# Two graph layers on a 4096 x 4096 matrix: row-ordered degree loads, 28 native blocks, beta on the diagonal

### What is the reference?

```python
# x: (4096, 128) f32    adj: (4096, 4096) f32, mostly zeros, with entries on the diagonal
# layer 0
A_hat = adj + I;  deg = sum(A_hat, axis=1);  d = where(deg > 0, rsqrt(deg), 0)
x = layernorm(x + ((d[:, None] * A_hat * d[None, :]) @ x) @ W.T + b)
# layer 1
scale = 1 / (sum(adj, axis=1) + beta)
agg = adj @ x + beta[:, None] * x
x = layernorm(x + (scale[:, None] * agg) @ kernel + bias)
```

### What was edited?

Panels are taken in ascending order. The first six panels get their degrees as before; those of panels 6 and 7 come from 16 additional 1 MB loads of the matrix in row order, each summed by one ScalarE activation with an accumulator. The blocks of columns 6 and 7 are then loaded once, late, and 13 blocks of the first six columns are loaded a second time. 28 blocks of layer 0 are native and 36 split. The low part of a block goes to a buffer beside its slot (one fp32r buffer per slot, `low_blocks`) instead of a ring of four halves; the slot is free again when TensorE has used the block, where it was free when the low part was made. The ring of high parts has 6 halves instead of 4. Layer 1 loads all its 64 blocks anew (the old one kept 8 of layer 0's), and is unrolled into the same list of uses as the end of layer 0. Beta is added to the diagonal of the block (J = I) by VectorE; the matmuls with the identity are gone. Shift (-mean x rstd) is computed by VectorE instead of GpSimd, and `positive` and `clamped` likewise.

```diff
-SLOTS = 12
-STAGING_SLOTS = 4
-RESULT_SLOTS = 3
-KEEP = [4] * 5 + [3, 3, 2]
-SPLIT = {(7, I) for I in range(8)} | {(6, I) for I in (1, 3, 5, 7)}
-NHI, NLO = 4, 4
+FROM_ROWS = 6
+SLOTS = 10
+STAGING_SLOTS = 3
+LATE_Y_SLOTS = 2
+EARLY_SLOTS = 2
+CHUNK_SLOTS = 3
+NHI = 6
+ROWS_BEHIND = 5
+RESIDUAL, STATS, MOMENTS, SHIFT = 4, 5, 6, 8
+STATS1, MOMENTS1, SHIFT1, NORMALISE1, STORE1, BIAS1 = 8, 10, 12, 13, 15, 14
+WHOLE = {(J, I) for J in range(5) for I in range(5) if (J, I) != (4, 4)} - {(4, I) for I in range(4)}
+WHOLE |= {(0, 5), (4, 4), (4, 2), (4, 0), (3, 5), (0, 7), (1, 7), (2, 7)}
+AGAIN = {(4, 0), (5, 0), (5, 1)} | {(J, I) for J in (6, 7) for I in range(5)}
+FILLS = {5: [(4, 6), (0, 7)], 4: [(5, 6), (1, 7)], 3: [(2, 7)], 2: [(3, 7)], 1: [(4, 7)], 0: [(5, 7)], 6: [], 7: []}
+ORDER = list(FILLS)
...
+    for t in range(FROM_ROWS + 1):
         first = list(range(min(2, t - 1))) if t > 1 else []
...
+        rest = [J for J in range(t) if J not in first] if t < FROM_ROWS else []
+        stages.append([Use(0, J, t) for J in first] + [Use(0, t - 1, I) for I in range(t - 1, -1, -1)] + [Use(0, J, t) for J in rest])
+    flow = [Use(0, 2, 6), Use(0, 3, 6)]
+    for e, I in enumerate(ORDER):
+        flow += [Use(0, J, i) for J, i in FILLS[I]] + [Use(0, 6, I), Use(0, 7, I)]
+        flow[-1].completes = e
+    for s in range(NP):
+        flow += [Use(1, J, s) for J in ORDER]
+        flow[-1].completes = NP + s
...
+    chunks = [Load(None, I, chunk=c) for I in range(FROM_ROWS, NP) for c in range(2 * T)]
+    for n, c in enumerate(chunks[:2 * T]):
+        row = out[FROM_ROWS - 2 + n // T]
+        row.insert(len(row) - 1 - 2 * (T - 1 - n % T), c)
+    chunks = chunks[2 * T:]
...
+    late = [Load(u.J, u.I, None, u) for u in stages[FROM_ROWS] + flow if u.layer == 1 or (u.J, u.I) not in here]
+    for n, c in enumerate(chunks):
+        late.insert(2 + 2 * n, c)
...
+            waits = {"whole": u.index + 1} if u.whole else {"half": 2 * u.index + 2}
...
+            def sum_chunk(l):
+
+                act.wait_ge(block_in[l.slot], l.arrived)
+                nc.scalar.activation(slot_of(l.slot), slot_of(l.slot), ACT.Copy,
+                                     accum_out=chunk_sum[:, l.I - FROM_ROWS, l.chunk % 2, l.chunk // 2:l.chunk // 2 + 1]).then_inc(chunks_done, 1)
...
-            def lo_half(q, h, slot, static):
-
-                vec.wait_ge(hi_ready, 2 * q + h + 1)
-                if not isinstance(q, int) or 2 * q + h >= NLO:
-                    vec.wait_ge(half_used, 2 * q + h - (NLO - 1))
...
+            def lo_use(u, h):
+
+                half = 2 * u.index + h
+                vec.wait_ge(hi_ready, half + 1)
+                here = slice(h * HALF, (h + 1) * HALF)
+                nc.vector.tensor_tensor(low_of(u.load.slot)[:, here], slot_of(u.load.slot)[:, here],
+                                        hi_a[:, half % NHI, :].bitcast(f32), ALU.subtract).then_inc(lo_ready, 1)
...
+            def late_diagonal(u):
+
+                own = diagonal(u.load.slot)
+                vec.wait_ge(block_in[u.load.slot], u.load.arrived)
+                if u.layer == 0:
+                    added = ident_wide
+                else:
+                    vec.wait_ge(beta_ready, u.I + 1)
+                    added = beta_diagonal[:, :].rearrange("p (k c) -> p k c", k=T)
+                nc.vector.tensor_tensor(own, own, added, ALU.add).then_inc(diagonal_ready, 1)
...
-                        for k in range(T):
-                            nc.tensor.matmul(acc[:, k * P:(k + 1) * P], self_f[:, k * F:(k + 1) * F], ident[:, :],
-                                             start=False, stop=False)
...
-            layer1_step(0, 0, first=True)
-            layer1_step(1, 1)
-            with pe.Fori(0, NP // 2 - 1) as r:
-                layer1_step(2 * r + 2, 0)
-                layer1_step(2 * r + 3, 1)
-            project(2 * NP - 1, projected(1), w1_sb, 1)
...
+            for n, u in enumerate(flow):
+                if u.layer == 0:
+                    layer0_block(u)
+                else:
+                    if u.I == 0:
+                        pe.wait_ge(proj_seen, 4)
+                        pe.wait_ge(x1_ready, ORDER.index(u.J) + 1)
+                    block_split(u, accumulator(u.I), hi_x[:, u.J, :], lo_x[:, u.J, :], u.J == ORDER[0], u.completes is not None)
+                if n >= 1 and flow[n - 1].completes is not None:
+                    project(flow[n - 1].completes)
+            project(2 * NP - 1)
```

More of the change, by code:

```diff
@@ L64, with __init__ @@
+WHOLE |= {(0, 5), (4, 4), (4, 2), (4, 0), (3, 5), (0, 7), (1, 7), (2, 7)}
+AGAIN = {(4, 0), (5, 0), (5, 1)} | {(J, I) for J in (6, 7) for I in range(5)}
+FILLS = {5: [(4, 6), (0, 7)], 4: [(5, 6), (1, 7)], 3: [(2, 7)], 2: [(3, 7)], 1: [(4, 7)], 0: [(5, 7)], 6: [], 7: []}
+ORDER = list(FILLS)
 class Use:
-    def __init__(self, J, I):
-        self.J, self.I, self.native = J, I, (J, I) not in SPLIT
+    def __init__(self, layer, J, I):
+        self.layer, self.J, self.I = layer, J, I
+        self.whole = layer == 0 and (J, I) in WHOLE
+        self.completes = None
@@ L71, with __init__, sequence @@
 class Load:
-    def __init__(self, J, I, degree_pos):
-        self.J, self.I, self.degree_pos = J, I, degree_pos
+    def __init__(self, J, I, degree_pos=None, use=None, chunk=None):
+        self.J, self.I, self.degree_pos, self.use, self.chunk = J, I, degree_pos, use, chunk
         self.waits = {}
-def layer0_uses():
+def sequence():
     stages = []
-    for t in range(LAST):
+    for t in range(FROM_ROWS + 1):
         first = list(range(min(2, t - 1))) if t > 1 else []
[L88 to L104, removed]
@@ L125, in place_blocks @@
 def place_blocks():
[L127 to L131, removed]
+    stages, flow = sequence()
+    load_stages = transfers(stages, flow)
+    uses = [u for st in stages for u in st] + flow
+    whole = split = 0
     for n, u in enumerate(uses):
         u.position = n
-        if u.native:
-            u.index, native = native, native + 1
+        if u.whole:
+            u.index, whole = whole, whole + 1
@@ L136, in place_blocks @@
         else:
             u.index, split = split, split + 1
[L139 to L159, removed]
+    loads = [l for st in load_stages for l in st]
@@ new lines, in place_blocks @@
+    for l in loads:
+        if l.use:
+            l.use.load = l
+    staging_end = next(u.position for u in uses if not u.whole) - SPLIT_AHEAD
+    late_y_end = next(u.position for u in uses if u.J == Y_LATE) - LATE_Y_AHEAD
+    first_done = next(u.position for u in flow if u.completes == 0)
+    ends = [len(uses) + 1] * SLOTS + [staging_end] * STAGING_SLOTS + [late_y_end] * LATE_Y_SLOTS + [first_done] * EARLY_SLOTS
+    until = dict(enumerate(ends))
+    free = [(s, {}) for s in sorted(until, key=until.get)]
@@ L160, in place_blocks @@
+    dropped, position, chunks = [], 0, 0
+    taken = dict.fromkeys(until, 0)
+    for n, l in enumerate(loads):
+        last = l.use.position if l.use else position
         while True:
-            fits = [f for f in free if last_use < until[f[0]]]
+            fits = [f for f in free if last < until[f[0]]]
             if fits:
                 break
-            if dropped and dropped[0].degree_pos >= 1:
-                d = dropped.pop(0)
-                free.append((d.slot, {"degrees": degree_count(d.I, d.degree_pos)}))
+            if dropped and ("degrees" in dropped[0][1] or len(dropped) >= CHUNK_SLOTS or chunks == 2 * T * (NP - FROM_ROWS)):
+                free.append(dropped.pop(0))
@@ L167, in place_blocks @@
                 continue
-            u = queue[position]
-            b = held[(u.J, u.I)]
-            u.load = b
+            u = uses[position]
+            b = u.load
             position += 1
[L172 to L176, removed]
+            waits = {"whole": u.index + 1} if u.whole else {"half": 2 * u.index + 2}
@@ L185, in place_blocks, with last_reads, two_gnn_layers @@
         l.arrived = 16 * taken[l.slot]
[L186 to L198, removed]
+        if l.chunk is not None:
+            chunks += 1
+            l.index = chunks
+            dropped.append((l.slot, {"chunks": chunks}))
+        elif l.use is None:
+            dropped.insert(next((i for i, d in enumerate(dropped) if "chunks" in d[1]), len(dropped)),
+                           (l.slot, {"degrees": degree_count(l.I, l.degree_pos)}))
+    def last_reads(first, count, end):
+        here = [l for l in loads if first <= l.slot < first + count]
+        return {"whole": sum(u.whole for u in uses[:end]), "half": 2 * sum(not u.whole for u in uses[:end]),
+                "degrees": max(degree_count(l.I, l.degree_pos) for l in here if l.degree_pos is not None),
+                "chunks": max([l.index for l in here if l.chunk is not None], default=0)}
+    return (stages, flow, load_stages, last_reads(SLOTS, STAGING_SLOTS, staging_end),
+            last_reads(SLOTS + STAGING_SLOTS, LATE_Y_SLOTS, late_y_end))
```

(212 more changed lines are left out.)

509 lines of the change are left out of this document (182 added, 327 removed).

### What does the profiler show before the change?

How to read it: one execution, slowest core, us unless ns; L and a number is a source line. 1 busy time by engine, 2 the same in 40 slices (tenths; PEclk the granted TensorE clock), 3 DMA queues, 4 the chain that set the end, 5 groups by cost and what they waited for, 6 DMA issues and landing times.

```text
span 508.6 us, 5318 instructions
## 1 busy us (share of the span) xinstructions
PE 436.0 (86%) x1592; PEld 286.0 (56%) x1592; DVE 385.1 (76%) x501; ACT 203.8 (40%) x282; POOL 85.4 (17%) x106
## 2 busy tenths in 40 slices
PE   0016777989999999999999988999999999999992
PEld 0012334444444444455675776887878777787871
DVE  3869696959485393598877687979797979797972
ACT  1000000000000000331566668778787878787861
POOL 0030202010100200202134432030303030303031
PEclk9999596989999999999999998999999999999997
DMA  8999949497899678664554176458989898988200
GB/s 340 416 421 419 422 164 406 187 362 320 323 421 421 280 250 316 209 239 165 182 180 158 61 247 247 166 193 334 369 327 354 343 365 336 352 343 350 94 21 21
DMA packets 21763, 141.41 MB, mean 278 GB/s; under 512 B 2545, under 2 KB 2801, under 8 KB 5105
## 3 DMA queue, kind: packets, MB, share of 16 engines
q1 hardware_dynamic: 19872, 138.42, 69.3%
q10 hardware_dynamic: 1872, 2.77, 1.5%
HBM read 139.08 MB, written 2.10 MB: 278 GB/s over the span
## 4 chain that ended last, share of the span: by engine, by line
issue 39%; PE 22%; DVE 16%; POOL 14%; DMA 5%; ACT 1%; SPq 1%; POOLq 0%; DVEq 0%
PE bank L758 19%; DVE work L555 11%; POOL rstd L406 5%; DMA blocks<-adj_in 4%; POOL vareps L401 3%; POOL negmean L402 3%; POOL clamped L390 2%; PE bank L801 2%; POOL power L393 1%; DVE lo_a L569 1%; ACT feat L451 1%; DVE work L579 1%; DMA result_slots<-adj_in 1%; DVE scaled L592 1%; SPq L341 1%
## 5 line engine op out<-in xcount | busy, mean ns | idle before, releaser
L429 ACT ACTIVATE hi_a<-blocks 128x1024 fp32r<-128x1024 f32 x152 | 156.3, 1053 | 247.7 <-PE bank L758 205.9
L569 DVE TENSOR_TENSOR lo_a<-blocks,hi_a 128x1024 fp32r<-128x1024 f32 x152 | 180.3, 1216 | 42.3 <-ACT hi_a L429 41.3
L758 PE MATMUL bank<-blocks,scaled 128*128 128x512 f32 x272 | 126.1, 615 | 0.3 <-DVE rowsum L584 0.3
L758 PEld LDWEIGHTS bank<-blocks,scaled 128*128 128x128 f32 x272 | 53.2, 198 | 63.8 <-issue 62.9
L555 DVE TENSOR_TENSOR work<-work,blocks 128x2048 f32<-128x2048 f32 x34 | 77.9, 2290 | 2.7 <-DMA blocks<-adj_in 0.6
L773 PE MATMUL bank<-hi_a,hi_x 128*128 128x512 f32 x192 | 76.3, 398 | 3.8 <-DVE lo_a L569 3.8
L774 PE MATMUL bank<-lo_a,hi_x 128*128 128x512 f32 x192 | 75.5, 393 | 0.0
L775 PE MATMUL bank<-hi_a,lo_x 128*128 128x512 f32 x192 | 75.5, 393 | 0.0
L773 PE MATMUL bank<-hi_a,hi_y 128*128 128x512 f32 x112 | 47.2, 422 | 6.3 <-DVE lo_a L569 5.5
L390 POOL TENSOR_SCALAR clamped<-rowsum 128x4 f32<-128x4 f32 x8 | 14.8, 1850 | 211.0 <-DVE rowsum L584 211.0
L758 PE MATMUL bank<-result_slots,scaled 128*128 128x512 f32 x88 | 43.1, 636 | 7.7 <-DVE scaled L592 5.9
(11 more groups left out here) (66 smaller groups left out, 384.7 us busy)
## 6 DMA issues: line engine op xcount, KB each, us to landing
blocks<-adj_in SPq DMA_DIRECT2D x109, 1024.0 KB, 6.6
result_slots<-adj_in SPq DMA_DIRECT2D x12, 1024.0 KB, 7.6
staging_slots<-adj_in SPq DMA_DIRECT2D x9, 1024.0 KB, 16.6
feat<-x_in SPq DMA_DIRECT2D x8, 256.0 KB, 15.6
out<-work ACTq DMA_DIRECT2D x8, 256.0 KB, 2.0
b_sb<-b_in ACTq DMA_DIRECT2D x2, 256.0 KB, 11.5
w_sb<-w0t_in ACTq DMA_DIRECT2D x1, 64.0 KB, 5.3
w_sb<-w_in ACTq DMA_DIRECT2D x1, 64.0 KB, 7.5
```

The costliest lines, as they stand in the source:

```text
L429: nc.scalar.activation(hi_a[:, buf, :], slot_of(slot)[:, h * HALF:(h + 1) * HALF], ACT.Copy).then_inc(hi_ready, 1)
L569: nc.vector.tensor_tensor(lo_a[:, (2 * static + h) % NLO, :], slot_of(slot)[:, h * HALF:(h + 1) * HALF], hi_part, ALU.subtract).then_inc(l ...
L758: last = nc.tensor.matmul(bank[u.I][:, :], scaled[:, u.J, k * F:(k + 1) * F], slot_of(u.load.slot)[:, k * B:(k + 1) * B], start=opens(u.I) ...
```

### What were the times without the change?

| what | value |
|---|---|
| time, median of 3 runs (lowest to highest) | 511.1 us (510.95 to 511.48) |
| span of the profiled execution | 508.6 us |
| TensorE matmul busy | 436.0 us (86%) |
| VectorE busy | 385.1 us (76%) |
| ScalarE busy | 203.8 us (40%) |
| GpSimd busy | 85.4 us (17%) |
| block loads | 130 of 1 MB (109 + 12 + 9) |
| moved by DMA | 141.41 MB, mean 278 GB/s |

### Faster or slower?

The kernel now needs 2.2% more time.

The new kernel took 522.1 us (521.24 to 522.74) against 511.02 us: a ratio of 1.0217, 95% interval 1.0197 to 1.0237. It is slower by 2.2%, and outside the range of 473 to 506 us.

A forecast was written before the change was run, and what follows sets the result against it. TensorE was taken to set the pace once the first panels are in. From 511 us, less 16, 14 and 10, plus 17 and 3, the sum was 491 us; the stated forecast was 489 us, range 473 to 506.

The forecast's parts named there:

- 17 us for these loads: Before row 7: new TensorE waiting of about 17 us until the row-ordered loads of both panels are summed.
- The step that failed most: Layer 0: TensorE sets the pace after the first panels, so 24 native blocks becoming split saves about 16 us.
- 16 us for 24 fewer native blocks: TensorE: a split block takes 2.74 us, a native one about 3.4; 24 x 0.66 = 16 us saved.
- another 10 us for degree work: 10 us saved by layer 1's first step and two panels' degree work in the tail of layer 0.
- 3 us for VectorE's additional low parts: Layer 0, VectorE: 24 more low parts of 2.4 us against 14 fewer degree additions of 2.29 us; 3 us added.
- the early gap: First 60 us: TensorE busy only 16.25 us while DMA is 98% busy; the gap of some 50 us stays.
- The second step that failed: Row 7: last row-ordered load (74) at 192 us, TensorE there near 175 us; about 17 us of waiting, partly hidden.
- the prediction's prices: TensorE's time a block: 2.74 us for a split one, about 3.4 us for a native one of eight passes.
- The prediction's way to the slower side: Late-freed buffers keep loads at 301 to 335 GB/s; load 74 near 226 us, TensorE waits 50 us, 516 us; slower 0.10.
- 14 us from the self term and the loop's restart: Layer 1: beta on the diagonal and unrolling remove 1.79 us a step, 8 x 1.79 = 14 us.
- a step of 23.2 us: Layer 1: a step falls from 24.97 us to 23.2 us, narrowly allowed by VectorE's work of about 22 us.

### Why was the prediction wrong?

The main cause of the slower time: the degrees of panels 6 and 7 by row-ordered loads cost 22 us. With these loads out of the kernel and their sums moved to the start it took 500.35 us, against 522.1 us with them and 510.9 us for the old kernel on that chip.

That is not the larger part of the miss. The prediction's sum, 491 us, had 17 us for these loads. Without that term it gives 474 us, and the kernel without the loads took 500.35: 26 of the 31 us between 491 and 522 are missing there, nearly all of them in layer 0, and 5 in the price of the loads.

**The step that failed most: that less work for TensorE shortens layer 0.** The prediction took off 16 us for 24 fewer native blocks, and part of another 10 us for degree work, and added 3 us for VectorE's additional low parts. TensorE was to set the pace after the first panels, and the early gap was to stay as it was. Up to ScalarE's last copy of a finished panel in layer 0 the traces show:

| kernel | last copy (us) | TensorE busy (us) | TensorE idle (us) | granted clock |
|---|---|---|---|---|
| old | 293.2 | 239.3 | 53.9 | 0.96 |
| new, without row-ordered loads | 297.6 | 228.8 | 68.8 | 0.93 |
| new | 320.2 | 235.1 | 85.1 | 0.90 |

So without the row-ordered loads TensorE was busy 10.5 us less and idle 14.9 us more. The traces show two kinds of idle time that the prediction did not have. First, the early gap grew: between 60 and 120 us TensorE was busy 46.44 us instead of 52.09, because it waited 8.0 and 4.4 us for the degrees of panels 2 and 3 where the old kernel waited 6.1 us and nothing. Second, VectorE's 24 more low parts, for which the prediction allowed 3 us, stand in its order among the degree additions. TensorE waited 6.82 us for the first of them (its only long wait between 120 and 180 us, where the old kernel had none): ScalarE had the high parts by 142.7 us, but VectorE first did the last work on panel 4's degrees and two additions for panel 5's, and came to the low part at 151.17 us. From there it put a low part of 2.35 us between every two additions, five in all, and was busy 27.3 of the 27.5 us from 148.9 us on. Its last addition for panel 5's degrees began at 175.8 us instead of 159.0; 9.5 of these 16.7 us were there at panel 4 already (139.3 against 129.8), the other 7.2 came in this stretch.

This account of layer 0 is read from the traces; no run took the low parts out. For the part that was there at panel 4, fewer buffers are a likely reason: 17, and 12 of them from the first split block on, instead of 19 and 15. The old kernel cut to 17 buffers took 521.82 us, 11 us more, with panel 5's last addition 6.4 us later. In the new kernel their number wasn't tried, so how the time divides between buffers and VectorE stays open.

**The second step that failed: that the new loads cost only a wait of some 17 us, at row 7.** There the prediction held the last load to land at 192 us (403 GB/s) and TensorE to arrive near 175 us. With the row sums free of cost TensorE finished the first block of row 7 only at 228 us, since 43 blocks stand before it (26 native and 17 split, 135 us by the prediction's prices instead of the 121 us it gave) and the earlier panels came late. So a load that landed at 192 us would have cost no wait there. In the new kernel the last load landed at 229.56 us, and the cost arose earlier, at block (3,6), where TensorE waited 10.32 us.

The prediction's sum had no term for ScalarE, which was only 40% busy in the old kernel. The sums stand in its order one before each split block, where each block needs 2.0 us of it and TensorE asks for one every 2.74 us: a sum of 1.9 us does not fit there. With only such sums put back at their old places, and no load, the kernel took 513.44 us, 13 us more than without. That acts in two ways, which no run separates there: a block then took ScalarE 4.5 us, so that TensorE ran out of work, and the last sum came late, and VectorE stood 7.66 us for it with the low part of block (3,6) behind it. In the new kernel ScalarE's two pieces take 3.8 us a block, and from 210 us on the loads set the pace, 4.96 us.

The Trainium skill, PSUM — Partial Sum Buffer, Engine vs sequencer instructions, says that ScalarE's and VectorE's queues are strictly first in, first out. The traces agree: in the new kernel VectorE held back the low part of block (3,6) for 8 us behind the sum over panel 7's chunks.

**Bytes were one part, not the whole.** With seven eighths of the row-ordered bytes gone and ScalarE nearly as busy as before, the kernel took 512.99 us, 9 us less; with panel 6's bytes alone gone 518.37 us. With VectorE taking up panel 7's sum four blocks later it took 515.03 us. These parts meet in the same wait (10.32 us of TensorE before block (3,6)), so they do not add up one by one.

**The prediction's way to the slower side was close partly by luck.** It had buffers that come free late, the last row-ordered load near 226 us, 50 us of waiting and 516 us. The load did land at 229.56 us, but the loads ran at 402 GB/s from 180 to 220 us, not at the old 301 to 335, and no such wait came.

**Layer 1 was nearly right.** Forecast were 14 us from the self term and the loop's restart, and a step of 23.2 us. Layer 1 became 14.5 us shorter (190.5 against 205.0 us from layer 0's last copy to the kernel's last), with steps of 23.3 us (five from 369.53 to 486.15 us) instead of 25.0. But 4.2 of the 14.5 us came in its first step (26.0 instead of 30.2 us), which the prediction had counted in the other 10 us; the seven others gave 10.3 us, where 12.5 were forecast. VectorE did allow it narrowly: 47.74 us of work in 50.

**The clock was left out.** After waits TensorE's granted clock is down, 0.83 on average from 220 to 260 us against 1.00 in the old kernel, and at the lower of its two levels (1.2 GHz) a pass begins every 0.43 us instead of every 0.23. So each wait costs more than its length: with the row-ordered loads TensorE was busy 6.3 us longer in layer 0 for the same 767 recorded passes (235.1 against 228.8 us), beside 16.3 us more of idle time.

### What carries over to other kernels?

Before side work goes to an engine with low average busy time, add it to that engine's work per block in the stretch where its place in the order falls, and compare with the bottleneck's pace there; an in-order engine turns it into a delay of everything behind it. Place such sums where the engine has no block to prepare, or let the consumer take them up only when it needs them. An early transfer can have three prices: bytes, a buffer, and the processing in order; take them away one at a time before blaming the bytes. And a saving on the engine that sets the pace counts only if its work arrives as early as before: ask first what the change does to the arrivals.

### What did the runs show that was not expected?

Two of 19 block buffers were worth 11 us to the old kernel (521.82 us with 17 of them). A sum of 128x2048 numbers on ScalarE took 1.91 us plus 0.19 us for reading the accumulator; the Trainium skill, ScalarE: Activation LUTs, What ACT_TABLE_LOAD costs, gives 186 ns + 0.833 ns a number for an activation without pointer operands, 1.89 us by an estimate from it, which agrees.
